# First attention with the values stationary: one kernel, one change to how probabilities meet values

## The chip, the cores and the metric

The kernel runs on one core of a Trainium2 chip (trn2). TensorE (PE in the profile) multiplies matrices, VectorE (DVE) and ScalarE (ACT) do elementwise work and read the products out of PSUM, GpSimd (POOL) fills constants and does the indirect DMAs, and SyncE (SP) issues the other DMAs. The metric is the device time of one execution in microseconds (us).

## The reference

Two layers are applied to `x` of shape 32 x 64 x 512. The change lies in the first attention of layer 0, so that part is shown; the rest follows in one line each.

```python
# layer 0: attention with 16 heads of 32, causal, over S = 64 tokens, in 32 independent sequences
q, k, v = proj(x, Wq), proj(x, Wk), proj(x, Wv)
q = q * minimum(cond, 4.0)
scores = einsum('bhqd,bhkd->bhqk', q, k) / sqrt(32)
attn = softmax(where(causal, scores, min), axis=-1)
out = einsum('bhqk,bhkd->bhqd', attn, v)
y = einsum('bsd,ed->bse', out, Wo)
# layer 0: feed-forward, weights looked up in a table of 16 values
h = silu(y @ lut[gate_idx].T) * (y @ lut[up_idx].T)
x = x + h @ lut[down_idx].T
# layer 1: a LoRA-adapted projection, then attention and a gated MLP over 8 selected tokens of each sequence
x = x + L1_ffn(x @ W.T + lora(x))
```

## The kernel before

The 2048 tokens are worked in 8 chunks (`NCA`) of 256 tokens (`CA`), that is four sequences. A chunk has two halves `t` of 128 tokens, each with two sequences `j` of 64. The eight chunks are eight *turns* of a loop; each engine has its own program of a turn, written out by hand, and the engines meet at counted semaphores. What follows is turn `i` by engine.

**TensorE** (`turn`, L650): `scores(i)` (L597); `out_transposes(i-1)` (L629); `keys(i+1)` (L565); `out_project(i-1)` (L640); `queries(i+1)` (L565 again); `prob_transposes(i)` (L606); `values(i+1)` (L586); `attend(i)` (L618). So while the softmax of chunk `i` is made elsewhere, TensorE projects the next chunk and multiplies the last one by Wo. Each of the three projections is 48 or 24 matmuls, since a float32 product is made of three single-pass products of a high and a low part. The attention's own matmuls are plain float32, and each of those shows as two MATMUL records in the trace.

`scores` multiplies 64 queries, stationary, by a block-diagonal copy of the keys, `kbd`, so that four heads come out side by side; 16 matmuls fill banks 0 to 3 of PSUM, with query rows of sequence `j` on partitions 64j to 64j+63. Two heads of probabilities are transposed at a time. Then `attend` takes the transposed probabilities of one sequence (64 columns) as stationary operand and moves a block-diagonal copy of the values, `vbd`, past it: 32 matmuls of 64 moving columns a turn. The product stands in banks 6 and 7 with queries on partitions, is multiplied by 1/rowsum by DVE into `oN`, is turned by eight transposes into banks 4 and 5, and split by ACT and DVE into the high and low part `oT` that the projection by Wo needs.

**ScalarE** (`turn`, L1031): waits for the scores, then the high part of `oT` (`split_out`, L1020); copies the keys into `kbd` (`copy_keys`, L981, 16 copies); exponentials (L1009); copies of the projected output (L1028), the queries (L987), the transposed probabilities (`copy_prob`, L1014); the high part of the chunk after next (L1003); in odd turns the high part of a weight table (L963); then, once `attend(i)` is through, the next values into `vbd` (`copy_values`, L997, eight copies).

**VectorE** (`turn`, L1424): `normalise(i-1)` (L1407); scale and mask (L1380); the low part of `oT` (`split_out`, L1415); row maxima and their subtraction (L1387, L1390); row sums and reciprocals (L1398, L1401); the low part of the chunk after next (L1350). Between these stand *units* of another job, the look-up of the feed-forward weights (`lut_units`, lines 1255 to 1327), some ten instructions a turn.

**PSUM**: banks 0 to 3 hold scores and then transposed probabilities; banks 4 and 5 hold values, transposed outputs and projected outputs in turn; banks 6 and 7 hold keys, queries and the attention's product in turn. In the eighth turn VectorE and ScalarE also make the first quarter of the feed-forward's input (`split_y(0)`), ahead of the last output's split. Behind the eighth turn follow the last output transposes and projection, and then the feed-forward (L706).

Of the kernel before, what the change touches and what calls it, by code (L numbers as in the profile page):

```python
# [27 lines left out]
P = 128  # L28
# [34 lines left out]
def adaln_ffn_kernel(nc, xT, w0, idx, lut, cond, causal, w1, aT, bmT, tokens_adapter, adapter_of_row, scalings,  # L63
# [3 lines left out]
    with ctx:  # L67
# [45 lines left out]
        vbd = at("vbd", o, [BC, NH0 // 2, 2 * HD0], F32); o += 8192  # L113
        w_raw = [at(f"w_raw{n}", w_at, [KD, D], F32) for n, w_at in enumerate((K1 + 4 * SLOT, K1 + SLOT, o, o + 8192))]
        prob = at("prob", o, [NP_, NH0, S], F32); o += 8192
        probT = at("probT", o, [NP_, NH0 // 2, P], F32); o += 8192
        oN = at("oN", o, [NP_, D], F32); o += 4096
# [162 lines left out]
        o_normed = sem("o_normed")  # L280
        ot_done = sem("ot_done")
# [243 lines left out]
        def _(pool):  # L525
# [5 lines left out]
            nc.gpsimd.memset(vbd[:, :, :, :], 0.0).then_inc(zeroed, 1)  # L531
# [25 lines left out]
        def _(pe):  # L557
# [44 lines left out]
            def prob_transposes(c):  # L602
                for t in range(NP_):
                    pe.wait_ge(exped, 2 * c + t + 1)
                    for m in range(NH0 // 2):
                        mm = nc.tensor.transpose(PS[:, 2 * t + m // 4, (m % 4) * P:(m % 4 + 1) * P],  # L606
                                                 prob[:, t, 2 * m:2 * m + 2, :].rearrange("p a b -> p (a b)"),
                                                 ident[:, :])
                    mm.then_inc(pt_done, 1)

            def attend(c):
                pe.wait_ge(q_copied, 2 * min_next(c) + 2)
                pe.wait_ge(v_copied, 2 * c + 2)
                for t in range(NP_):
                    pe.wait_ge(pt_copied, 2 * c + t + 1)
                    for j in range(2):
                        for m in range(NH0 // 2):
                            mm = nc.tensor.matmul(PS[64 * j:64 * j + 64, 6 + t, m * 64:(m + 1) * 64],  # L618
                                                  probT[:, t, m, 64 * j:64 * j + 64], vbd[:, 2 * t + j, m, :],
                                                  start=True, stop=True, skip_group_check=True)  # L620
                    mm.then_inc(pv_done, 1)

            def out_transposes(c):
                if not (isinstance(c, int) and c == NCA - 1):
                    pe.wait_ge(v_copied, 2 * c + 4)
                for t in range(NP_):
                    pe.wait_ge(o_normed, 2 * c + t + 1)
                    for e in range(KD):
                        mm = nc.tensor.transpose(PS[:, 4 + t, e * P:(e + 1) * P], oN[:, t, e * P:(e + 1) * P], ident[:, :])  # L629
                    mm.then_inc(ot_done, 1)  # L630

            def out_project(c):
                pe.wait_ge(ot_hi, 2 * c + 2)
                pe.wait_ge(ot_lo, 2 * c + 2)
# [15 lines left out]
            def turn(i, first=False, last=False):  # L650
                scores(i)
                if not first:
                    out_transposes(i - 1)
# [30 lines left out]
            out_transposes(NCA - 1)  # L684
# [265 lines left out]
        def _(act):  # L950
# [60 lines left out]
            def copy_prob(c):  # L1011
                for t in range(NP_):
# [44 lines left out]
            act.wait_ge(zeroed, 2)  # L1057
# [15 lines left out]

            split_y(0)
            split_out(NCA - 1)
# [176 lines left out]
        def _(dve):  # L1252
# [150 lines left out]
            def normalise(i):  # L1403
                for t in range(NP_):
                    dve.wait_ge(pv_done, 2 * i + t + 1)
                    dve.wait_ge(soft, SOFT * i + 7 + t)
                    nc.vector.tensor_tensor(oN[:, t, :].rearrange("p (h d) -> p h d", d=HD0),  # L1407
                                            PS[:, 6 + t, :].rearrange("p (h d) -> p h d", d=HD0),
                                            rowinv[:, t, :].unsqueeze(2).to_broadcast([P, NH0, HD0]),
                                            ALU.mult).then_inc(o_normed, 1)  # L1410

            def split_out(i):
                for t in range(NP_):
                    dve.wait_ge(ot_hi, 2 * i + t + 1)
                    nc.vector.tensor_tensor(oT[1][:, :, t * P:(t + 1) * P],  # L1415
                                            PS[:, 4 + t, :].rearrange("p (e q) -> p e q", e=KD),
# [7 lines left out]
            def turn(i, first=False, last=False, split=True):  # L1424
                u = turn_unit[i]
                early = 0 if i in begun_in_turn or last else 2
                if not first:
                    normalise(i - 1)
                    lut_units(u, early)
                    u += early  # L1430
                scale_and_mask(i)
                if not first:
                    split_out(i - 1)
                subtract_max(i)
                lut_units(u, early // 2)
                u += early // 2
                sums(i)
                lut_units(u, turn_unit[i + 1] - u)
# [424 lines left out]
```

## Time and profile before

| | |
|---|---|
| median of 3 runs | 977.41 us (976.68 to 979.3) |
| the profiled execution, its own time | 980.19 us |
| its span | 978.2 us |
| TensorE busy in the span | 898.4 us, 92% |
| VectorE, ScalarE busy | 669.0 us, 351.3 us |
| mean granted TensorE clock | 0.966 |

A *line* such as L618 is that line of the kernel. A timeline or chain row gives the start in the span, how long the group took from first start to last end, the engine, the line, the operation and how many instructions; in brackets stands how long the engine had been idle and what released it. A PE record lasts longer than its share of the engine, because matmuls are pipelined: the number of records over the busy time gives their pace.

### The profile page before, as it was taken

The page shows a single profiled execution, that of the slowest core. Times are in us where ns is not written, and L with a number is a line of the kernel's source. Part 1 is how long each engine was busy: PE and PEld are TensorE (multiplying, and loading weights), DVE is VectorE, ACT ScalarE, POOL GpSimd, SP SyncE. Part 2 cuts the span into 40 slices and gives each one's busy share as a digit, 9 for nine tenths or more (in the row PEclk, how much of TensorE's full clock was granted, in tenths as well). Part 3 has the DMA queues.
Part 4 walks back from the last instruction along what each step waited for, and adds up shares of the span by engine and source line. Part 5 has one row for each costly group of instructions (what it writes and reads, how often), then busy time and mean ns, then how long its engine had stood idle before and what let it go on. Part 6 is the DMA issues. An engine that isn't in the chain of part 4 may idle for free.

```text
span 978.2 us, 13146 instructions
## 1 busy us (share of the span) xinstructions
PE 898.4 (92%) x5190; PEld 753.9 (77%) x5190; DVE 669.0 (68%) x814; ACT 351.3 (36%) x673; POOL 11.9 (1%) x15
## 2 busy tenths in 40 slices
PE   3789999999979999999997999999997599796997
PEld 3689999999967788788886888888786244685996
DVE  5487967959762988888886887534444375676664
ACT  5347646664452221221211122222221011574553
POOL 2000000000000000000000000000000100000000
PEclk9999999999988999999998999999999699998999
DMA  7002011111054210010000100003634703621000
GB/s 269 22 2 76 22 59 40 41 38 38 22 167 151 103 32 16 17 33 0 32 17 17 31 19 22 34 0 148 233 115 171 322 1 129 257 87 44 1 0 21
DMA packets 23747, 69.62 MB, mean 71 GB/s; under 512 B 2848, under 2 KB 11424, under 8 KB 21152
## 3 DMA queue, kind: packets, MB, share of 16 engines
q1 hardware_dynamic: 23232, 67.59, 18.9%
q0 software_dynamic: 480, 1.57, 0.4%
q8 instruction: 21, 0.34, 0.1%
q14 instruction: 14, 0.11, 0.0%
HBM read 56.05 MB, written 13.11 MB: 71 GB/s over the span
## 4 chain that ended last, share of the span: by engine, by line
PE 86%; DVE 5%; ACT 4%; DMA 3%; issue 2%; POOL 0%; SPq 0%; DVEq 0%; ACTq 0%
PE PS L706 23%; PE PS L724 11%; PE PS L565 9%; PE PS L834 6%; PE PS L640 5%; PE PS L919 5%; PE PS L586 4%; PE PS L772 4%; PE PS L597 3%; PE PS L618 2%; PE PS L931 2%; PE PS L882 2%; DMA h_dram<-h_tile 1%; PE PS L606 1%; ACT kbd L981 1%
## 5 line engine op out<-in xcount | busy, mean ns | idle before, releaser
L706 PE MATMUL PS<-ys,wtabA 128*128 (+1 forms) x576 | 136.7, 394 | 6.9 <-DVE wtabA L1338 5.1
L706 PEld LDWEIGHTS PS<-ys,wtabA 128*128 128x128 f32 x576 | 109.4, 190 | 30.8 <-issue 7.1
L565 PE MATMUL PS<-xs,w_sb 128*128 128x256 f32 x768 | 100.5, 293 | 23.3 <-DVE xs L1350 16.6
L565 PEld LDWEIGHTS PS<-xs,w_sb 128*128 128x128 f32 x768 | 98.1, 201 | 24.0 <-issue 20.5
L1084 ACT ACTIVATE sg<-PS 128x512 f32<-128x512 f32 x44 | 26.3, 599 | 212.6 <-PE PS L706 212.6
L706 PE MATMUL PS<-ys,wtabB 128*128 (+1 forms) x384 | 89.7, 389 | 0.0
L706 PEld LDWEIGHTS PS<-ys,wtabB 128*128 128x128 f32 x384 | 72.1, 188 | 15.0
L1472 DVE TENSOR_TENSOR hf<-sg,PS 128x512 f32<-128x512 f32 x44 | 30.5, 693 | 65.1 <-ACT sg L1084 37.1
L724 PE MATMUL PS<-hs,wtabA 128*128 128x512 f32 x288 | 69.2, 389 | 0.0
L724 PEld LDWEIGHTS PS<-hs,wtabA 128*128 128x128 f32 x288 | 54.1, 188 | 11.2
L1255 DVE TENSOR_SCALAR spare<-bit,lut_diff,lut_sb 128x1536 int32<-128x1536 int32 x55 | 58.7, 1090 | 0.0
L640 PE MATMUL PS<-oT,w_sb 128*128 128x256 f32 x384 | 52.6, 302 | 4.3 <-DVE oT L1415 4.3
L640 PEld LDWEIGHTS PS<-oT,w_sb 128*128 128x128 f32 x384 | 51.7, 211 | 4.9 <-issue 3.0
L981 ACT COPY kbd<-PS 32x256 f32<-32x256 f32 x128 | 46.6, 364 | 22.7 <-PE PS L565 21.2
L919 PEld LDWEIGHTS PS<-h2s,gus 128*128 128x128 f32 x384 | 49.9, 199 | 4.2 <-issue 3.0
L919 PE MATMUL PS<-h2s,gus 128*128 128x256 f32 x384 | 50.4, 290 | 2.7 <-issue 2.7
L1461 DVE TENSOR_TENSOR x<-PS,x 128x2048 f32<-128x2048 f32 x16 | 36.7, 2292 | 22.3 <-PE PS L724 22.3
L1090 ACT CAST hs<-hf 128x512 fp32r<-128x512 f32 x44 | 27.3, 621 | 64.6 <-DVE hf L1472 41.2
L772 PE MATMUL PS<-w_sb,x1s 128*128 128x512 f32 x192 | 48.0, 399 | 0.0
L724 PE MATMUL PS<-hs,wtabB 128*128 128x512 f32 (+1 forms) x192 | 46.3, 390 | 0.2 <-DVE hs L1482 0.2
L586 PE MATMUL PS<-w_sb,xs 128*128 128x512 f32 x192 | 45.6, 393 | 0.0
L724 PEld LDWEIGHTS PS<-hs,wtabB 128*128 128x128 f32 (+1 forms) x192 | 36.0, 188 | 8.1 <-issue 0.6
(206 smaller groups left out, 1472.6 us busy)
## 6 DMA issues: line engine op xcount, KB each, us to landing
idx_raw<-in_idx SPq DMA_DIRECT2D x22, 384.0 KB, 3.1
w_raw<-in_w SPq DMA_DIRECT2D x5, 1024.0 KB, 6.6
xr<-in_xT SPq DMA_DIRECT2D x8, 512.0 KB, 3.7
y_dram<-yc SPq DMA_DIRECT2D x8, 512.0 KB, 3.2
y_raw<-y_dram SPq DMA_DIRECT2D x4, 1024.0 KB, 9.1
x<-in_xT SPq DMA_DIRECT2D x1, 4096.0 KB, 16.2
wq_sb<-in_wq SPq DMA_DIRECT2D x2, 2048.0 KB, 7.8
h_dram<-h_tile SPq DMA_DIRECT2D x16, 256.0 KB, 2.0
```

The costliest lines, as they stand in the source:

```text
L565: mm = nc.tensor.matmul(out, w_sb[w][a][:, k, e * P:(e + 1) * P], xs[b][:, k, :], start=(n == 0), stop=(n == 3 * KD - 1))
L586: mm = nc.tensor.matmul(PS[:, 4 + t, :], xs[a][:, k, t * P:(t + 1) * P], w_sb[2][b][:, k, :], start=(n == 0), stop=(n == 3 * KD - 1))
L640: mm = nc.tensor.matmul(out, w_sb[3][a][:, k, e * P:(e + 1) * P], oT[b][:, k, :], start=(n == 0), stop=(n == 3 * KD - 1))
L706: mm = nc.tensor.matmul(PS[:, 4 + 2 * p + q, :], w[a][:, q * D + k * P:q * D + (k + 1) * P], ys[b][:, k, bass.ds(c * CF, CF)], start=(n == ...
L724: mm = nc.tensor.matmul(PS[:, d, :], w[a][0:rows, 2 * D + d * P:2 * D + (d + 1) * P], hs[b][0:rows, p, :], start=(f == 0 and n == 0), stop ...
L772: nc.tensor.matmul(PS[:, t % 2, :], x1s[a][c % 2][:, k, t * P:(t + 1) * P], w1_sb[b][:, k, :], start=(n == 0), stop=False)
L834: mm = nc.tensor.matmul(PS[:, m % 4, :], hT[:, k, sb * P:(sb + 1) * P], w[:, k, nt * 512:(nt + 1) * 512], start=(k == 0), stop=(k == KD - 1))
L919: mm = nc.tensor.matmul(PS[:, 4 + u, q * SEL:(q + 1) * SEL], gus[a][:, u, q * KD + k, :], h2s[b][:, k, :], start=(n == 0), stop=(n == 3 * ...
L981: ins = nc.scalar.copy(kbd[32 * h:32 * h + 32, e, :, h * S:(h + 1) * S], src)
L1255: return nc.vector.tensor_scalar(dst.bitcast(I32), bit3[:, :], lut_diff[:, j:j + 1], lut_sb[:, j:j + 1].bitcast(I32), ALU.bitwise_and, ALU ...
L1461: nc.vector.tensor_tensor(part, PS[:, 0:KD, :], part, ALU.add).then_inc(acc_added, 1)
L1472: nc.vector.tensor_tensor(hf[:, p, :], sg[:, p, :], PS[:, 5 + 2 * p, :], ALU.mult).then_inc(mul_done, 1)
```

## The change

The values become the stationary operand of `attend`, one head (32 columns) at a time, and the transposed probabilities move past them, as a block-diagonal tile of 128 columns, two sequences wide. The output stands with its features on partitions, so the eight output transposes and `oN` go. The row sum can't be divided out behind it any more, so DVE divides the probabilities before they are transposed. `copy_prob` writes the two diagonal blocks of `probT`, whose other blocks GpSimd zeroes once; `copy_values` is a plain copy. `split_out` reads banks 6 and 7, into which the next keys are projected, so its wait stands ahead of the keys.

```diff
@@ GpSimd
-            nc.gpsimd.memset(vbd[:, :, :, :], 0.0).then_inc(zeroed, 1)
+            pool.wait_ge(w_lo, 4)
+            nc.gpsimd.memset(probT[:, :, :, :], 0.0).then_inc(zeroed, 1)
@@ TensorE
             def prob_transposes(c):
                 for t in range(NP_):
-                    pe.wait_ge(exped, 2 * c + t + 1)
+                    pe.wait_ge(p_normed, 2 * c + t + 1)
...
-                    for j in range(2):
-                        for m in range(NH0 // 2):
-                            mm = nc.tensor.matmul(PS[64 * j:64 * j + 64, 6 + t, m * 64:(m + 1) * 64],
-                                                  probT[:, t, m, 64 * j:64 * j + 64], vbd[:, 2 * t + j, m, :],
-                                                  start=True, stop=True, skip_group_check=True)
+                    for h in range(NH0):
+                        mm = nc.tensor.matmul(PS[32 * (h % 4):32 * (h % 4) + 32, 6 + t, (h // 4) * P:(h // 4 + 1) * P],
+                                              v_sb[:, t, h * HD0:(h + 1) * HD0], probT[:, t, h, :],
+                                              start=True, stop=True, skip_group_check=True)
                     mm.then_inc(pv_done, 1)
...
-                for t in range(NP_):
-                    pe.wait_ge(o_normed, 2 * c + t + 1)
-                    for e in range(KD):
-                        mm = nc.tensor.transpose(PS[:, 4 + t, e * P:(e + 1) * P], oN[:, t, e * P:(e + 1) * P], ident[:, :])
-                    mm.then_inc(ot_done, 1)
...
             def turn(i, first=False, last=False):
                 scores(i)
                 if not first:
-                    out_transposes(i - 1)
+                    pe.wait_ge(ot_hi, 2 * i)
+                    pe.wait_ge(ot_lo, 2 * i)
                 if not last:
                     keys(i + 1)
@@ ScalarE
-                    for j in range(2):
-                        for h in range(2):
-                            src = PS[64 * j:64 * j + 64, 4 + t, :].rearrange("p (m h d) -> p m h d", h=2, d=HD0)[:, :, h, :]
-                            ins = nc.scalar.copy(vbd[64 * h:64 * h + 64, 2 * t + j, :, h * HD0:(h + 1) * HD0], src)
-                    ins.then_inc(v_copied, 1)
+                    nc.scalar.copy(v_sb[:, t, :], PS[:, 4 + t, :]).then_inc(v_copied, 1)
...
             def copy_prob(c):
...
-                    nc.scalar.copy(probT[:, t, :, :].rearrange("p a b -> p (a b)"),
-                                   PS[:, 2 * t:2 * t + 2, :].rearrange("p a b -> p (a b)")).then_inc(pt_copied, 1)
+                    for h in range(2):
+                        for j in range(2):
+                            src = PS[64 * h:64 * h + 64, 2 * t:2 * t + 2, :].rearrange("p a (m j q) -> p (a m) j q", j=2, q=S)
+                            dst = probT[64 * j:64 * j + 64, t, :, j * S:(j + 1) * S].rearrange("p (m h) q -> p m h q", h=2)
+                            ins = nc.scalar.copy(dst[:, :, h, :], src[:, :, j, :])
+                    ins.then_inc(pt_copied, 1)
 
             def split_out(c):
                 for t in range(NP_):
-                    act.wait_ge(ot_done, 2 * c + t + 1)
+                    act.wait_ge(pv_done, 2 * c + t + 1)
                     nc.scalar.copy(oT[0][:, :, t * P:(t + 1) * P],
-                                   PS[:, 4 + t, :].rearrange("p (e q) -> p e q", e=KD)).then_inc(ot_hi, 1)
+                                   PS[:, 6 + t, :].rearrange("p (e q) -> p e q", e=KD)).then_inc(ot_hi, 1)
...
+            split_out(NCA - 1)
             split_y(0)
-            split_out(NCA - 1)
             copy_y(NCA - 1)
@@ VectorE
             def normalise(i):
                 for t in range(NP_):
-                    dve.wait_ge(pv_done, 2 * i + t + 1)
                     dve.wait_ge(soft, SOFT * i + 7 + t)
-                    nc.vector.tensor_tensor(oN[:, t, :].rearrange("p (h d) -> p h d", d=HD0),
-                                            PS[:, 6 + t, :].rearrange("p (h d) -> p h d", d=HD0),
-                                            rowinv[:, t, :].unsqueeze(2).to_broadcast([P, NH0, HD0]),
-                                            ALU.mult).then_inc(o_normed, 1)
+                    nc.vector.tensor_tensor(prob[:, t, :, :], prob[:, t, :, :],
+                                            rowinv[:, t, :].unsqueeze(2).to_broadcast([P, NH0, S]),
+                                            ALU.mult).then_inc(p_normed, 1)
...
                 if not first:
-                    normalise(i - 1)
-                    lut_units(u, early)
-                    u += early
+                    split_out(i - 1)
                 scale_and_mask(i)
-                if not first:
-                    split_out(i - 1)
                 subtract_max(i)
-                lut_units(u, early // 2)
-                u += early // 2
+                lut_units(u, early)
+                u += early
                 sums(i)
+                normalise(i)
                 lut_units(u, turn_unit[i + 1] - u)
...
+            split_out(NCA - 1)
             split_y(0)
-            normalise(NCA - 1)
-            split_out(NCA - 1)
```

TensorE's program from the second half of `attend(0)` into the first turn of the loop, before. (In all these rows the names are those of the code with a buffer number behind, the line is that of the kernel the row belongs to, and the sizes are those of the output's partitions and columns.)

```order
L618 MATMUL PS<-vbd,probT 64x64 [waits pt_copied]
L618 MATMUL PS<-vbd,probT 64x64 x15
L681 UNCONDITIONAL_BRANCH
L681 ISA
L597 MATMUL PS<-kbd,qT 64x256 [waits k_copied,q_copied]
L597 MATMUL PS<-kbd,qT 64x256 x15
L625 ISA
L627 REGISTER_ALU [waits v_copied]
L629 MATMUL PS<-ident,oN 128x128 [waits o_normed]
L629 MATMUL PS<-ident,oN 128x128 x3
```

The same place in the changed kernel.

```order
L616 MATMUL PS<-probT,v_sb 32x128 [waits pt_copied]
L616 MATMUL PS<-probT,v_sb 32x128 x15
L671 UNCONDITIONAL_BRANCH
L671 ISA
L596 MATMUL PS<-kbd,qT 64x256 [waits k_copied,q_copied]
L596 MATMUL PS<-kbd,qT 64x256 x15
L571 REGISTER_ALU [waits ot_lo,ot_hi]
L564 MATMUL PS<-xs_76,w_sb_0_71 128x256 [waits x_lo,x_hi]
```

The transposes between scores and keys are gone, and both halves of the split output are waited for there, where they were waited for only ahead of the projection (L640).

VectorE's program of turn 2, from its first instruction to the reciprocals, before.

```order
L1407 TENSOR_TENSOR oN<-PS,rowinv 128x512 [waits soft,pv_done] x2
L1255 TENSOR_SCALAR spare_68<-bit_63,lut_diff,lut_sb 128x1536 [waits lut_seq]
L1306 COPY_PREDICATED wsumA<-bit_66,spare_67 128x1536 [waits lut_seq]
L1380 SCALAR_TENSOR_TENSOR prob<-PS,beta,mask 128x1024 [waits pt_done,s_done]
L1380 SCALAR_TENSOR_TENSOR prob<-PS,beta,mask 128x1024
L1415 TENSOR_TENSOR oT_92<-PS,oT_91 128x4x128 [waits ot_hi] x2
L1387 TENSOR_REDUCE rowmax<-prob 128x16 [waits soft] x2
L1390 TENSOR_TENSOR prob<-prob,rowmax 128x1024 [waits soft] x2
L1309 COPY_PREDICATED whalfA<-bit_65,spare_68 128x1536 [waits lut_seq]
L1398 TENSOR_REDUCE rowsum<-prob 128x16 [waits exped] x2
L1401 RECIPROCAL rowinv<-rowsum 128x16 [waits soft] x2
```

And in the changed kernel, from the first instruction of turn 2 to the division.

```order
L1406 TENSOR_TENSOR oT_91<-PS,oT_90 128x4x128 [waits ot_hi] x2
L1373 SCALAR_TENSOR_TENSOR prob<-PS,beta,mask 128x1024 [waits pt_done,s_done]
L1373 SCALAR_TENSOR_TENSOR prob<-PS,beta,mask 128x1024
L1380 TENSOR_REDUCE rowmax<-prob 128x16 [waits soft] x2
L1383 TENSOR_TENSOR prob<-prob,rowmax 128x1024 [waits soft] x2
L1248 TENSOR_SCALAR spare_68<-bit_63,lut_diff,lut_sb 128x1536 [waits lut_seq]
L1299 COPY_PREDICATED wsumA<-bit_66,spare_67 128x1536 [waits lut_seq]
L1391 TENSOR_REDUCE rowsum<-prob 128x16 [waits exped] x2
L1394 RECIPROCAL rowinv<-rowsum 128x16 [waits soft] x2
L1399 TENSOR_TENSOR prob<-prob,rowinv 128x1024 [waits soft] x2
```

The low part of the output moved ahead of scaling and masking, and the division moved behind the sums, over 128x1024 elements instead of 128x512.

ScalarE's copies of a turn behind the queries, before.

```order
L1014 COPY probT<-PS 128x1024 [waits pt_done] x2
L1003 CAST xs_76<-xr 128x1024 [waits x_in,v_done]
L963 CAST wtabA_57<-wsumA 128x1536 [waits lut_seq]
L997 COPY vbd<-PS 64x8x32 [waits v_done,pv_done]
L997 COPY vbd<-PS 64x8x32 x3
L997 COPY vbd<-PS 64x8x32 [waits v_done]
```

And in the changed kernel.

```order
L1007 COPY probT<-PS 64x8x64 [waits pt_done]
L1007 COPY probT<-PS 64x8x64 x3
L990 CAST xs_76<-xr 128x1024 [waits x_in,v_done]
L954 CAST wtabA_57<-wsumA 128x1536 [waits lut_seq]
L985 COPY v_sb<-PS 128x512 [waits v_done,pv_done]
L985 COPY v_sb<-PS 128x512 [waits v_done]
```

The probabilities take eight copies instead of two (the first two of these rows stand twice), the values two instead of eight; the order is the same.

## Rows read from the trace of the kernel before

**Rows 1.** Two stretches: PE, PEld, DVE, ACT, POOL busy, granted clock, DMA, GB/s.

```profile
60.00:267.00 207.00, 207.00 (x1855) 192.55 (x1854) 166.39 (x159) 114.59 (x223) 0.00 (x0) 1.00 0.13 40
267.00:305.00 38.00, 29.14 (x233) 27.04 (x231) 18.14 (x19) 16.50 (x25) 0.00 (x0) 0.78 0.32 108
```

**Rows 2.** The chain that ended last, turn 4: start, length, engine and line.

```profile
174.01 1.02 PE PS L629 x8
175.03 5.75 PE PS L565 x48
...
194.05 5.46 PE PS L586 x24
199.51 3.16 PE PS L618 x61
...
206.30 1.02 PE PS L629 x8
```

**Rows 3.** Groups by line and shape, 60 to 260 us: busy, mean ns.

```profile
L597 PE MATMUL PS<-kbd,qT 128*64 128x256 f32 x192 | 23.1, 381 | 0.0
L618 PE MATMUL PS<-vbd,probT 128*64 128x64 f32 x384 | 20.4, 225 | 0.0
...
L1390 DVE TENSOR_TENSOR prob<-prob,rowmax 128x1024 f32<-128x1024 f32 x12 | 14.1, 1224 | 0.0
...
L987 ACT COPY qT<-PS 128x512 f32<-128x512 f32 x14 | 8.2, 587 | 30.5 <-PE PS L565 30.5
```

**Rows 4.** The same view, TensorE, 770 to 835 us.

```profile
L834 PE MATMUL PS<-wk_sb,hT 128*128 128x512 f32 x32 | 14.4, 592 | 0.0
```

**Rows 5.** Timeline of turn 4, ScalarE and VectorE.

```profile
174.69 1.08 ACT L1020 CAST oT<-PS 128x512 fp32r<-128x512 f32 x2 [1.07 <-PE PS L629]
...
177.79 1.27 DVE L1415 TENSOR_TENSOR oT<-PS,oT 128x512 fp32r<-128x512 f32 x2
...
187.61 0.39 DVE L1401 RECIPROCAL rowinv<-rowsum 128x16 f32<-128x16 f32 x2
...
193.21 1.94 ACT L1014 COPY probT<-PS 128x1024 f32<-128x1024 f32 x2 [0.29 <-PE PS L606]
```

**Rows 6.** Timeline of the start: constants, first values, first turn.

```profile
1.43 3.50 POOL L530 MEMSET kbd<- 128x4096 f32 x1
...
41.08 1.50 ACT L997 COPY vbd<-PS 64x256 f32<-64x256 f32 x4 [1.21 <-PE PS L586]
...
42.79 3.67 PE L597 MATMUL PS<-kbd,qT 128*64 128x256 f32 x32 [1.75 <-issue]
...
46.40 6.01 PE L565 MATMUL PS<-xs,w_sb 128*128 128x256 f32 x48
...
55.68 7.45 PE L565 MATMUL PS<-xs,w_sb 128*128 128x256 f32 x48 [3.28 <-ACT kbd L981]
```

**Rows 7.** Timeline of the eighth turn and what follows it.

```profile
267.27 3.62 PE L597 MATMUL PS<-kbd,qT 128*64 128x256 f32 x31
...
274.75 8.66 PE L640 MATMUL PS<-oT,w_sb 128*128 128x256 f32 x48 [2.83 <-DVE oT L1415]
...
285.47 3.38 PE L618 MATMUL PS<-vbd,probT 128*64 128x64 f32 x64 [0.32 <-ACT probT L1014]
...
286.13 1.49 ACT L963 CAST wtabC<-wsumC 128x1536 fp32r<-128x1536 f32 x1
...
287.64 1.76 DVE L1338 TENSOR_TENSOR wtabC<-wsumC,wtabC 128x1536 fp32r<-128x1536 f32 x1 [5.90 <-ACT wtabC L963]
...
291.65 1.28 DVE L1407 TENSOR_TENSOR oN<-PS,rowinv 128x512 f32<-128x512 f32 x2
...
295.85 8.41 PE L640 MATMUL PS<-oT,w_sb 128*128 128x256 f32 x48 [1.49 <-DVE oT L1415]
```

**Rows 8.** A shorter wait of TensorE, in the timeline.

```profile
697.94 0.63 PE L766 MATMUL PS<-ident,x 128*128 128x128 f32 x4 [2.10 <-DVE out_tile L1565]
```

**Rows 9.** Busy time and granted clock (PEclk) around that wait.

```profile
694.00:700.00 6.00, 3.90 (x20) 3.00 (x19) 3.20 (x7) 1.44 (x3) 0.00 (x0) 1.00 0.52 195
```

More of the change, by code:

```diff
@@ L112, in adaln_ffn_kernel @@
         kbd = at("kbd", o, [KD, BC, 4 * S], F32); o += 16384
-        vbd = at("vbd", o, [BC, NH0 // 2, 2 * HD0], F32); o += 8192
+        v_sb = at("v_sb", o, [NP_, D], F32); o += 4096
         w_raw = [at(f"w_raw{n}", w_at, [KD, D], F32) for n, w_at in enumerate((K1 + 4 * SLOT, K1 + SLOT, o, o + 8192))]
         prob = at("prob", o, [NP_, NH0, S], F32); o += 8192
-        probT = at("probT", o, [NP_, NH0 // 2, P], F32); o += 8192
-        oN = at("oN", o, [NP_, D], F32); o += 4096
+        probT = at("probT", o, [NP_, NH0, P], F32); o += 16384
         oT = [at(f"oT{i}", o + 4096 * i, [KD, CA], F32R) for i in range(2)]; o += 8192
@@ L279, in adaln_ffn_kernel @@
         pv_done = sem("pv_done")
-        o_normed = sem("o_normed")
-        ot_done = sem("ot_done")
+        p_normed = sem("p_normed")
         ot_hi = sem("ot_hi")
@@ L615, in attend, with out_project @@
                     pe.wait_ge(pt_copied, 2 * c + t + 1)
-                    for j in range(2):
-                        for m in range(NH0 // 2):
-                            mm = nc.tensor.matmul(PS[64 * j:64 * j + 64, 6 + t, m * 64:(m + 1) * 64],
-                                                  probT[:, t, m, 64 * j:64 * j + 64], vbd[:, 2 * t + j, m, :],
-                                                  start=True, stop=True, skip_group_check=True)
+                    for h in range(NH0):
+                        mm = nc.tensor.matmul(PS[32 * (h % 4):32 * (h % 4) + 32, 6 + t, (h // 4) * P:(h // 4 + 1) * P],
+                                              v_sb[:, t, h * HD0:(h + 1) * HD0], probT[:, t, h, :],
+                                              start=True, stop=True, skip_group_check=True)
                     mm.then_inc(pv_done, 1)
-            def out_transposes(c):
+            def out_project(c):
                 if not (isinstance(c, int) and c == NCA - 1):
                     pe.wait_ge(v_copied, 2 * c + 4)
-                for t in range(NP_):
-                    pe.wait_ge(o_normed, 2 * c + t + 1)
-                    for e in range(KD):
-                        mm = nc.tensor.transpose(PS[:, 4 + t, e * P:(e + 1) * P], oN[:, t, e * P:(e + 1) * P], ident[:, :])
-                    mm.then_inc(ot_done, 1)
-            def out_project(c):
-                pe.wait_ge(ot_hi, 2 * c + 2)
-                pe.wait_ge(ot_lo, 2 * c + 2)
                 for e in range(KD):
@@ L683, in _ @@
             turn(NCA - 1, last=True)
-            out_transposes(NCA - 1)
+            pe.wait_ge(ot_hi, 2 * NCA)
+            pe.wait_ge(ot_lo, 2 * NCA)
             out_project(NCA - 1)
@@ L1011, in copy_prob @@
             def copy_prob(c):
+                if c == 0:
+                    act.wait_ge(zeroed, 2)
                 for t in range(NP_):
                     act.wait_ge(pt_done, 2 * c + t + 1)
-                    nc.scalar.copy(probT[:, t, :, :].rearrange("p a b -> p (a b)"),
-                                   PS[:, 2 * t:2 * t + 2, :].rearrange("p a b -> p (a b)")).then_inc(pt_copied, 1)
+                    for h in range(2):
[4 more added lines that the diff above has]
+                    ins.then_inc(pt_copied, 1)
             def split_out(c):
                 for t in range(NP_):
-                    act.wait_ge(ot_done, 2 * c + t + 1)
+                    act.wait_ge(pv_done, 2 * c + t + 1)
                     nc.scalar.copy(oT[0][:, :, t * P:(t + 1) * P],
-                                   PS[:, 4 + t, :].rearrange("p (e q) -> p e q", e=KD)).then_inc(ot_hi, 1)
+                                   PS[:, 6 + t, :].rearrange("p (e q) -> p e q", e=KD)).then_inc(ot_hi, 1)
             def copy_y(c, stored=True):
@@ L1055, in turn @@
                     convert(2 * begun_in_turn[i + 1])
-            act.wait_ge(zeroed, 2)
+            act.wait_ge(zeroed, 1)
             copy_keys(0, 0)
@@ L1415, in split_out @@
                     nc.vector.tensor_tensor(oT[1][:, :, t * P:(t + 1) * P],
-                                            PS[:, 4 + t, :].rearrange("p (e q) -> p e q", e=KD),
+                                            PS[:, 6 + t, :].rearrange("p (e q) -> p e q", e=KD),
                                             oT[0][:, :, t * P:(t + 1) * P].bitcast(F32), ALU.subtract).then_inc(ot_lo, 1)
```

## The prediction

> **What bounds the kernel now.** I read the stages first [rows 1]: from 60 to 267 us, seven turns less the first one's start, TensorE is busy all the time at the full clock, VectorE 166 us of the 207 and ScalarE 115. In the eighth turn and behind it, 267 to 305 us, it is busy 29 of 38 us at a mean clock of 0.78. Then I read the chain of waits for a turn [rows 2]: every piece is TensorE's own, one turn takes 206.30 - 174.01 = 32.3 us, and no other engine stands in it. So what counts in the middle turns is TensorE's own work, and any wait that the change puts into it. Last I read prices by line and shape [rows 3, 4] and the timelines of a turn, the start and the end [rows 5 to 7].
>
> **What the matmul rows say of pace.** A full-width float32 record of 512 moving columns takes 14.4/32 = 0.45 us [rows 4], so 256 columns would take about 0.22 us. The scores' records, of 256 columns on 64 output columns, take 23.1/192 = 0.12 us [rows 3]: the two column halves of the array, used in turn, work side by side. `attend` takes 20.4/384 = 0.053 us for 64 moving columns [rows 3], about an eighth of 0.45: its eight matmuls in a row go to the same half, and nothing overlaps.
>
> **The attention's product, -1.0 us a turn.** There are still 32 matmuls, 64 records, a turn, now with 128 moving columns: 0.45/4 = 0.11 us each if alone, 7.2 us a turn. Consecutive heads go to four different quarters of the array. Bounds: if nothing overlaps, 7.2 us; if two at a time do, as in the scores, 3.5 us; if all four do, 1.75 us. The two-tile row is the nearest, and there the overlap is complete (0.12 against 0.22), so I go near the full end, but not to it, since both records of a matmul go to one quarter and the next three matmuls have to be queued past them: 2.1 us. Before, the time from attend's first record (199.51) to the end of the scores (206.30) is 6.8 us [rows 2]; the scores alone took 3.67 us [rows 6]. After, 2.1 + 3.67 + 0.1 for the change from quarters to halves, where the old pieces overlapped a little, is 5.9: -0.95, times seven turns, **-6.7 us**.
>
> The measured speedup that the Trainium skill gives for packing three column tiles of 32 is 2.38 (TensorE: Matmul & The Clock Gate, Part 3: Packing small matmuls), which would be about 3.2 for four, and the product an estimated 2.2 us a turn; the scores' rows, with two tiles, agree with a speedup near the number of tiles. The skill also says that changing the tiling mode, not only the tile, drains the engine (TensorEngine Tiling (Array Packing), Key Properties), which speaks against a tile of 32 between tiles of 64: by that rule seven drains come in where scores used to start beside attend's last records; the chain shows that overlap at present, as TensorE's pieces there leave no gap.
>
> **The transposes and the new wait, +1.3 us a turn.** Eight output transposes go: 1.02 us a turn in the chain [rows 2]. In their place TensorE, once the scores are through, waits for both halves of the split output, because the keys are projected into the banks where it stands. And ScalarE doesn't begin the split before the scores are done (`act.wait_ge(s_done, i + 1)` stands ahead of `split_out`), though the product is ready some 3.6 us earlier. So there stand in line: ScalarE's two casts, 1.08 us [rows 5]; VectorE's second subtraction, which ends 0.59 + 1.27 = 1.9 us after ScalarE's start (its first waits for the first cast, which I price as the like copy of 0.59, and its two take 1.27 [rows 3, 5]); and about 0.15 us for the signals. That is 2.05 us against 0.75 from the end of the scores to the keys' first weights before (an estimate: the transposes' 1.02 less a quarter, since a piece of the chain starts where the last record before it ends, and the engine has by then begun the next). **+1.3 us** times the six turns 1 to 6 is **+7.8 us**. Behind the waiting instruction TensorE's whole turn is queued, and all others wait for that. The bounds: 1.1 (only the casts) less 0.75 is +0.3, and with VectorE late by one look-up unit, +3.
>
> **The clock, +1.4 us.** Six new waits of 2.05 us. After waits of 3.28 and 2.83 us the clock fell: the projection behind them took 7.45 us where the same took 6.01 [rows 6], and 8.66 where the chain has 5.75 for as many [rows 2, 7]. After one of 2.10 it didn't [rows 8, 9]. Mine lie at the short edge, so I take one fall of six, at 7.45 - 6.01 = 1.44. The bounds are none and six.
>
> **What is hidden.** The division costs VectorE two 128x1024 products, 1.22 us each as that of the maxima [rows 3], less the 1.28 that the two of 128x512 take [rows 7]: +1.1 us a turn, of (207 - 166)/6.4 turns = 6.4 us idle [rows 1]. It is new on the way to the transposes, though. In turn 4 the reciprocals ended at 188.0, 14.0 us after the scores [rows 2, 5], behind exponentials that wait for ScalarE's key copies; those now start 1.3 later with the keys, so the division ends near 14.0 + 1.3 + 2.4 = 17.7. TensorE comes to the transposes 2.05 + three projections of 5.75 = 19.3 us after the scores. So 1.6 us of cover are left, less in odd turns, where ScalarE has a conversion ahead; with the cover gone, each us late is a us of the turn. ScalarE's eight copies of 64x512 instead of two of 128x1024 take some 8 x 0.52 = 4.2 us (0.59 for one alone, 1.08 for two of the same length [rows 3, 5]) instead of 1.94, and lie under the values' projection of 5.46 us [rows 2, 5]. It gets 1.9 us back from the values (twice 1.50 for eight copies, now 1.08 for two [rows 5, 6]), also off the path. The memset of `probT`, 3.5 us as that of `kbd`, which is as large [rows 6], runs near 30 us; the first copy into it comes near 63.
>
> **Start and end.** Turn 0's scores wait for the last four value copies, 1.50 us [rows 6]; one copy of 0.59 takes their place: **-0.9 us**. In the eighth turn the product waits longer, since the division stands ahead of the transposes: the product ended 288.85 - 270.89 = 18.0 us after the scores, and I add 2.4 for the division and 2.3 for the longer copies, less 1.75 for the low part that is done before: 20.9 at the most. ScalarE's table cast of 1.49 begins ahead of that, when its last copy is done at about 19.0, VectorE's 1.76 follows on it, then the split's 1.28 [rows 7]: Wo's projection begins some 23.7 us after the scores. Before it was 295.85 - 270.89 = 25.0, with the first input quarter's split, the division and the transposes all ahead of it. **-1.3 us**, between -4 and +2, as the clock goes.
>
> **Sum:** -6.7 + 7.8 + 1.4 - 0.9 - 1.3 = +0.3, on the profiled execution's 980.2, which stands 2.8 above the median of 977.4: **977.7 us**, no change that can be told, since a measurement of this kernel tells about 0.3%, 2.9 us. Its own range is 974.7 to 980.3.
>
> **The rivals.**
> - *All four quarters overlap and the clock stays* (chance 0.19). 1.75 instead of 2.1 is 7 x 0.35 = 2.5, and 1.4 for the clock: 973.8 us. For it speaks how complete the overlap of the scores is; against it the waits' length.
> - *Only two records overlap, the other side* (0.15): both records of one matmul share a quarter, and if the engine looks one matmul ahead the product costs 3.5, that is 1.4 more than I take, times seven: 987.5 us, slower. It decides from a product of about 2.5 us a turn.
> - *The clock falls at every new wait* (0.14): 5 x 1.44 = 7.2 more: 984.9 us. For it speaks that 2.83 was enough, against it that 2.10 wasn't.
> - *VectorE is late* (0.09): the look-up units that follow the division end later by its 2.4 us, and in odd turns the table's low part (1.76 [rows 7]) stands between them and the next split. I have it done 1.2 us ahead of the scores' end. If not, its delay goes one to one into TensorE's wait, in up to three turns, and turns even ones if the exponentials shift: +3 to +6, 982 us.
> - *No overlap at quarter width* (0.02): 7.2 us, 5.1 more in seven turns: 1013 us.
> - The forecast as written has 0.41.
>
> **Chances.** Faster by over 0.3%: the first rival's 0.18 and a corner of the forecast, 0.05. Slower: 0.15 + 0.14 + 0.08 less what falls short of the bound, and the corner above, 0.36 in all. Within: 0.41. The range holds both nearest rivals' times: 972 to 988 us.
>
> **What would show it.** In the changed kernel's chain a turn's new piece of TensorE at the product of some 2.1 us for 64 records (3.5 or 7 for the rivals); a wait of some 2 us ahead of the keys in turns 1 to 6 that ends with VectorE's low part, where that of the output stands right behind ScalarE's; no wait at the transposes of probabilities in turns 1 to 6; a granted clock near 1.00 from 60 to 260 us, with one dip. A turn would be 32.3 - 0.95 + 1.3 = 32.65 us long. I am wrong if the product's records don't overlap beyond two, if the clock dips in most turns, or if VectorE doesn't come to the split in time.

## The result: 0.6% slower, with a clock that fell behind five of six new waits

| | before | changed |
|---|---|---|
| median of 5 runs | 977.41 us | 983.76 us (982.97 to 985.39) |
| profiled execution, its own time | 980.19 us | 984.36 us |
| span | 978.2 us | 982.5 us |

The ratio is 1.0061, with a 95% interval of 1.0045 to 1.0077: 6 us slower, between 4.4 and 7.5. That is inside the stated range, 972 to 988 us, but not in the 974.7 to 980.3 of the forecast itself. The place where it came out is that of the third rival, 984.9 us, which had a chance of 0.14.

The same two stretches as in [rows 1], in the changed kernel (PE, PEld, DVE, ACT, POOL busy, granted clock, DMA share, GB/s):

```profile
60.00:267.00 207.00, 193.16 (x1720) 175.98 (x1720) 166.15 (x156) 118.20 (x223) 0.00 (x0) 0.96 0.12 40
267.00:305.00 38.00, 27.23 (x263) 23.00 (x262) 24.29 (x22) 19.62 (x29) 0.00 (x0) 0.83 0.32 108
```

TensorE, which had been busy for all 207 us, is now idle for 14 of them, and the mean clock of the stretch is 0.96 instead of 1.00. The end of the stage, where the clock was 0.78, is a little better, 0.83. Over a whole execution the mean granted clock was 0.958 to 0.961 in all five of the changed kernel, so the profiled one, 0.959, stands for them.

The chain of one turn, as in [rows 2]:

```profile
170.48 1.88 PE PS L616 x64
172.36 3.63 PE PS L596 x32
175.99 0.02 issue
176.02 0.59 ACT oT L1013
176.61 0.02 issue
176.63 0.52 DVE oT L1406
177.16 0.08 issue
177.24 0.69 DVE oT L1406
177.93 0.34 issue
178.28 7.49 PE PS L564 x48
185.77 5.76 PE PS L629 x48
```

The product (L616) takes 1.88 us. Behind the scores (L596) the chain leaves TensorE: a cast on ScalarE, two subtractions on VectorE, signals, 2.29 us in all. ScalarE's second cast doesn't show, since it runs beside the first subtraction. Then the keys (L564) take 7.49 us for the work that took 5.75 [rows 2]; at full pace a projection behind a wait takes 5.98, since no record before it covers its start. The 48 matmuls behind them (L629) are back at 5.76.

The six waits of the changed kernel, in the timeline of TensorE (the bracket has the idle time ahead of the row and what ended it):

```profile
77.75 5.99 PE L564 MATMUL PS<-xs,w_sb 128*128 128x256 f32 x48 [2.31 <-DVE oT L1406]
...
110.26 7.48 PE L564 MATMUL PS<-xs,w_sb 128*128 128x256 f32 x48 [2.31 <-DVE oT L1406]
...
144.26 7.49 PE L564 MATMUL PS<-xs,w_sb 128*128 128x256 f32 x48 [2.31 <-DVE oT L1406]
...
178.28 7.49 PE L564 MATMUL PS<-xs,w_sb 128*128 128x256 f32 x48 [2.31 <-DVE oT L1406]
...
212.29 7.49 PE L564 MATMUL PS<-xs,w_sb 128*128 128x256 f32 x48 [2.31 <-DVE oT L1406]
...
246.30 7.47 PE L564 MATMUL PS<-xs,w_sb 128*128 128x256 f32 x48 [2.31 <-DVE oT L1406]
```

All are 2.31 us long. Behind the first the projection runs at full pace, 5.99 us; behind the other five it takes 7.48 us, 1.5 more. A turn is 178.28 - 144.26 = 34.0 us long, where it was 32.3.

The parts that were to be hidden, by shape, 60 to 260 us, as in [rows 3]:

```profile
L1007 ACT COPY probT<-PS 64x512 f32<-64x512 f32 x48 | 27.9, 582 | 2.3 <-PE PS L605 1.8
...
L1399 DVE TENSOR_TENSOR prob<-prob,rowinv 128x1024 f32<-128x1024 f32 x12 | 14.1, 1216 | 0.0
```

The division costs 1.22 us each, as priced, and the eight copies of a turn 8 x 0.58 = 4.7 us. In the middle turns neither ends a wait of TensorE.

The end of the stage, as in [rows 7]:

```profile
290.65 3.67 PE L605 MATMUL PS<-ident,prob 128*128 128x128 f32 x16 [4.63 <-DVE prob L1399]
295.15 1.93 PE L616 MATMUL PS<-probT,v_sb 128*32 128x128 f32 x32 [0.83 <-ACT probT L1007]
297.44 1.67 PE L616 MATMUL PS<-probT,v_sb 128*32 128x128 f32 x32 [0.35 <-ACT probT L1007]
302.02 7.49 PE L629 MATMUL PS<-oT,w_sb 128*128 128x256 f32 x48 [2.91 <-DVE oT L1406]
```

Here the division is bare: 4.63 us of idle TensorE ahead of the transposes. Wo's last projection still starts 302.02 - 277.98 = 24.0 us after the scores, one less than the 25.0 before.

### The profile page after: what moved, and what is told of

The parts are those of the page before. It is cut to its first block, busy times and chain, and to the rows that moved or that the text cites. A ratio compares the mean times of both kernels' runs of the same rounds, so it can differ in the third digit from the quotient of the medians.

```text
span 982.5 us, 12990 instructions
## 1 busy us (share of the span) xinstructions
PE 887.9 (90%) x5126; PEld 738.3 (75%) x5126; DVE 678.3 (69%) x814; ACT 357.3 (36%) x673; POOL 14.1 (1%) x15
## 3 DMA queue, kind: packets, MB, share of 16 engines
q1 hardware_dynamic: 23232, 67.59, 18.7%
## 4 chain that ended last, share of the span: by engine, by line
PE 83%; DVE 7%; ACT 4%; DMA 3%; issue 2%; POOL 0%; SPq 0%; DVEq 0%; ACTq 0%
PE PS L697 23%; PE PS L715 11%; PE PS L564 10%; PE PS L825 6%; PE PS L910 5%; PE PS L585 4%; PE PS L629 4%; PE PS L763 4%; PE PS L596 3%; PE PS L922 2%; PE PS L873 2%; PE PS L605 1%; PE PS L616 1%; DMA h_dram<-h_tile 1%; ACT kbd L972 1%
## 5 line engine op out<-in xcount | busy, mean ns | idle before, releaser
L564 PE MATMUL PS<-xs,w_sb 128*128 128x256 f32 x768 | 108.3, 307 | 37.3 <-DVE xs L1343 16.9
L564 PEld LDWEIGHTS PS<-xs,w_sb 128*128 128x128 f32 x768 | 105.9, 216 | 40.6 <-issue 37.1
L715 PEld LDWEIGHTS PS<-hs,wtabA 128*128 128x128 f32 x288 | 54.1, 188 | 11.2
L629 PE MATMUL PS<-oT,w_sb 128*128 128x256 f32 x384 | 49.0, 289 | 5.0 <-DVE oT L1406 2.9
L629 PEld LDWEIGHTS PS<-oT,w_sb 128*128 128x128 f32 x384 | 48.1, 198 | 5.6 <-issue 3.1
```

The costliest lines, as they stand in the source:

```text
L564: mm = nc.tensor.matmul(out, w_sb[w][a][:, k, e * P:(e + 1) * P], xs[b][:, k, :], start=(n == 0), stop=(n == 3 * KD - 1))
L629: mm = nc.tensor.matmul(out, w_sb[3][a][:, k, e * P:(e + 1) * P], oT[b][:, k, :], start=(n == 0), stop=(n == 3 * KD - 1))
L715: mm = nc.tensor.matmul(PS[:, d, :], w[a][0:rows, 2 * D + d * P:2 * D + (d + 1) * P], hs[b][0:rows, p, :], start=(f == 0 and n == 0), stop ...
```

## The experiments

The runs of the kernel before beside these had a median of 979.3 us, so ratios are compared, not times. The changed kernel stands at 1.0061.

### The wait taken away

ScalarE splits the last output before it waits for the scores. Nothing else moves.

```diff
             def turn(i, first=False, second=False, last=False, split=True):
-                act.wait_ge(s_done, i + 1)
                 if not first:
                     split_out(i - 1)
+                act.wait_ge(s_done, i + 1)
```

> ScalarE splits the last output before it waits for the scores instead of behind them; nothing else differs from the changed kernel. My theory (the wait of 2.31 us ahead of the keys exists only because ScalarE starts its casts behind the scores, and five of the six waits also pull the clock down for the projection behind): six waits less is 13.9 us, five falls less is 5 x 1.5 = 7.5 us, so 983.8 - 21.4 = 962.4 us, within 2.5, with no wait over 0.5 us ahead of the keys and the clock at 1.00 between 60 and 265 us. The rival (the wait was cover for the division, which now becomes the bound): TensorE waits some 1.5 us ahead of the probability transposes in each turn instead, and the time is 970 to 975 us.

Measured: ratio 0.9852 (0.9833 to 0.9871), 21 thousandths below the changed kernel, which is 20.4 us; the theory wanted 21.4. Two of the six waits in its timeline of TensorE:

```profile
136.46 5.98 PE L564 MATMUL PS<-xs,w_sb 128*128 128x256 f32 x48 [0.43 <-DVE oT L1406]
...
167.26 5.98 PE L564 MATMUL PS<-xs,w_sb 128*128 128x256 f32 x48 [0.60 <-DVE oT L1406]
```

The waits are 0.43 to 0.60 us, a little over what I had expected at most, and every projection of keys takes 5.98. The transposes of probabilities wait nowhere in the middle turns, so the rival, that the wait had covered the division, falls. A turn is 30.7 us long. The six waits still add up to 3.0 us, so 10.8 of 13.9 are gone, and with 7.5 for the clock that is 18.3 us; the two profiled executions differ by 18.7.

### The wait left, the idle time filled

```diff
                 if not first:
+                    if not last:
+                        pe.wait_ge(v_copied, 2 * i + 2)
+                        for n in range(16):
+                            nc.tensor.matmul(PS[:, 4, 0:CA], w_sb[1][0][:, 0, 0:P], w_sb[1][0][:, 1, 0:CA],
+                                             start=True, stop=True, skip_group_check=True)
                     pe.wait_ge(ot_hi, 2 * i)
                     pe.wait_ge(ot_lo, 2 * i)
```

> The changed kernel with the wait ahead of the keys left as it is, but TensorE multiplies 16 times (128x256, single pass, about 0.12 us each, into a bank that is overwritten later) between the scores and that wait in turns 1 to 6; the products are thrown away. My theory, that the falls of the clock are caused by the idle 2.3 us: the clock stays at 1.00 and the keys' projection takes 6.0 instead of 7.5 us in five turns, 983.8 - 7.5 = 976.3 us, within 1.5, though TensorE does more work. The rival, that the slow projection comes from something else (operands just written, or the change from 64-column to 128-column tiles): no gain, 983.8 us or a little more.

Measured: ratio 0.9982 (0.9971 to 0.9994), 7.9 thousandths below the changed kernel, 7.7 us. TensorE does 96 matmuls more, its wait ends no earlier, and the kernel is faster. Its chain:

```profile
168.65 3.60 PE PS L596 x32
172.25 2.11 PE PS L645 x16
174.36 0.20 issue
174.57 5.98 PE PS L564 x48
```

From the scores' end to the keys it is 2.31 us as before, but the keys take 5.98, in this turn and in the five others. The interval and that of the changed kernel don't meet. This parts the two costs of the wait: 7.7 us are the clock's, and they go when the idle time is filled. The rival falls too: the filling matmuls are now the ones that follow the change from 64-column tiles, and they take 2.11 / 16 = 0.13 us each, about what they were priced at.

### Half of it filled

The same with eight matmuls.

```diff
-                        for n in range(16):
+                        for n in range(8):
```

> The changed kernel with 8 instead of 16 thrown-away multiplications ahead of the wait in turns 1 to 6 (see e2_filled_wait), so that some 1.2 us of idle TensorE are left. My theory (2.3 us of idle are just enough to bring the clock down, as 2.10 us in the trace before were not): no fall, the same time as with 16, ratio 0.998. The rival (any idle at this place brings it down in part of the turns): between 0.998 and 1.006.

Measured: ratio 0.9977 (0.9965 to 0.9989), no different from sixteen. The fourth of the six places in its timeline:

```profile
175.00 5.98 PE L564 MATMUL PS<-xs,w_sb 128*128 128x256 f32 x48 [1.16 <-DVE oT L1411]
```

With 1.16 to 1.24 us of idle time in each of the six places, the granted clock of 60 to 267 us is 1.00. But the theory that I wrote down, that 2.3 us are just enough to bring the clock down and 2.10 are not, doesn't hold: in the eighth turn of this same execution TensorE waits 2.06 us ahead of the projection by Wo, and that then takes 7.47 us.

### Four matmuls in a row on the same quarter

```diff
-                    for h in range(NH0):
+                    for h in [4 * (n % 4) + n // 4 for n in range(NH0)]:
```

> The changed kernel with the heads of attend taken in the order 0, 4, 8, 12, 1, 5, ..., so that four matmuls in a row go to the same quarter of the array; results are the same. If the short product of 1.88 us a turn comes from four quarters working side by side, the order destroys most of it: 64 records of 0.107 us in line are 6.9 us, less some overlap at the seven changes of quarter, so 5 to 6.5 us, and 983.8 + 7 x (3.1 to 4.6) = 1006 to 1016 us. The rival, that a record on 32 output columns is simply shorter than one on 128: the order changes nothing, 983.8 us.

Measured: ratio 1.0176 (1.0143 to 1.0208), 11.2 us over the changed kernel. The order counts, so a narrow record is not short by itself; but the size is about half of what I had expected. The chain has the product at

```profile
174.97 4.26 PE PS L616 x64
```

and the starts of its first records, in ns from the first, show why. Above stands the changed kernel's order, below this one's:

```
four quarters in turn: 0 6 13 20 | 133 140 146 153 | 242 249 256 262 | 351 358 365 371 | 461 ...
same quarter in a row: 0 133 242 351 461 466 570 601 679 710 788 819 | 928 934 1037 1067 ...
```

In the changed kernel four records start within 20 ns, and each next four 109 ns behind the last ones (the first step is 133). In this one a quarter's records also stand 109 ns apart, but the next quarter's first four begin beside the last four. A turn has eight rows of eight records, each row on one quarter, and seven borders between them with four pairs each. In line the 64 records would be 64 x 0.109 = 7.0 us; it is 4.26. I had expected too little overlap at the borders.

The product's 4.26 - 1.88 in seven turns is 16.7 us, more than the 11.2. The rest came back through the clock; the same six waits in this kernel's timeline:

```profile
79.00 5.98 PE L564 MATMUL PS<-xs,w_sb 128*128 128x256 f32 x48 [2.31 <-DVE oT L1406]
113.87 5.98 PE L564 MATMUL PS<-xs,w_sb 128*128 128x256 f32 x48 [2.31 <-DVE oT L1406]
148.78 7.46 PE L564 MATMUL PS<-xs,w_sb 128*128 128x256 f32 x48 [2.34 <-DVE oT L1406]
185.14 5.98 PE L564 MATMUL PS<-xs,w_sb 128*128 128x256 f32 x48 [2.31 <-DVE oT L1406]
220.02 5.98 PE L564 MATMUL PS<-xs,w_sb 128*128 128x256 f32 x48 [2.31 <-DVE oT L1406]
254.93 7.46 PE L564 MATMUL PS<-xs,w_sb 128*128 128x256 f32 x48 [2.34 <-DVE oT L1406]
```

Two falls instead of five, at waits that differ by 0.03 us at most: 3 x 1.5 = 4.5 us, and 16.7 - 4.5 = 12.2. In the eighth turn the last projection by Wo also runs at full pace, 5.99 us instead of 7.49.

### Two quarters in turn

```diff
-                    for h in range(NH0):
+                    for h in [4 * (n // 2 % 4) + n % 2 + 2 * (n // 8) for n in range(NH0)]:
```

> The changed kernel with the heads ordered so that only two quarters take turns (0 and 1 for eight matmuls, then 2 and 3), results the same. If each quarter streams at its own pace, two at a time, the product is 64 x 0.107 / 2 = 3.4 us instead of 1.88, about 3.2 with overlap at the three borders: 983.8 + 7 x 1.4 = 993.5 us. The rival, that the pace is set by how fast matmuls are issued and not by the quarters: no change, 983.8 us.

Measured: ratio 1.0076 (1.0055 to 1.0097), 1.5 us over the changed kernel, whose 1.0061 lies inside this interval, so the two can't be told apart. The product takes

```profile
172.98 2.42 PE PS L616 x64
```

that is 0.54 more a turn, 3.8 us in seven, where I had expected 1.4 a turn; five of six waits were followed by a fall again. The two profiled executions differ by 2.3 us; why it isn't 3.8 was not followed up. The miss in the product's size is the same as above: the next pair of quarters begins beside the last records of the pair before, and at many places of this order four records run at once.

### The old product with its halves in turn

The kernel before, with nothing of the change in it but this:

```diff
-                    for j in range(2):
-                        for m in range(NH0 // 2):
+                    for m in range(NH0 // 2):
+                        for j in range(2):
                             mm = nc.tensor.matmul(PS[64 * j:64 * j + 64, 6 + t, m * 64:(m + 1) * 64],
```

> The kernel before with one loop nest of attend turned inside out: the sequence j runs inside the pair of heads m, so consecutive matmuls go to the two halves of the array in turn; same matmuls, same results. My theory (each part of the array streams on its own, and the old order used one at a time): the 64 records take 1.7 to 1.8 us a turn instead of 3.2, so 7 x 1.45 = 10.1 us less: a ratio to the kernel before of 0.9897. The rival (records of 64 moving columns are already issued as fast as they can be, 0.05 us each, so that nothing is to be had without longer moving operands): ratio 1.000.

Measured: ratio 0.9905 (0.9889 to 0.9921), 9.3 us faster than before; 10.1 were expected. Its chain:

```profile
164.16 2.02 PE PS L618 x64
166.17 3.52 PE PS L597 x32
169.70 1.06 PE PS L629 x8
```

The product takes 2.02 instead of some 3.2 us a turn, where the change brings it to 1.88. So nearly all that the change wins at the product was there without it, by the order of one loop. What this order doesn't win are the eight transposes, 1.06 us here.

### The division left out

On the kernel with the early split; `normalise` isn't called, and the transposes wait for `exped`.

```diff
-                    pe.wait_ge(p_normed, 2 * c + t + 1)
+                    pe.wait_ge(exped, 2 * c + t + 1)
...
                 sums(i)
-                normalise(i)
```

> The kernel with the early split (e1_early_split) with the division by the row sums left out, and the transposes waiting for the exponentials: its output lacks that division. My theory (the division, 2.35 us of VectorE ahead of the transposes, lies under the projections in turns 1 to 6 and is bare only in the eighth turn): the transposes of the eighth turn start about 2.8 us earlier and nothing else changes, ratio 0.9852 - 0.0029 = 0.9823. The rival (it presses on every turn): 2.8 + 6 x 1 us or more, ratio 0.976.

Measured: ratio 0.9805 (0.9788 to 0.9821), 4.6 us under the early split where 2.8 were expected and at least 8.8 under the rival. The wait ahead of the transposes of the eighth turn, first in this kernel, then in the early split:

```profile
266.07 2.23 PE L605 MATMUL PS<-ident,prob 128*128 128x128 f32 x16 [0.88 <-ACT prob L996]
```

```profile
269.70 3.63 PE L605 MATMUL PS<-ident,prob 128*128 128x128 f32 x16 [4.71 <-DVE prob L1399]
```

TensorE waits 3.8 us less there. From the keys of one middle turn to those two turns later it is 198.28 - 137.13 = 61.15 us without the division and 197.89 - 136.46 = 61.43 with it, so by that some 0.8 us over all six middle turns. So the division is hidden in the middle turns to within that, and bare in the eighth, where I had sized it 1 us too small.

### The end of the stage, on top of the early split

In the eighth turn ScalarE and VectorE split the last output ahead of the weight table's parts, and VectorE makes the second half's four copies behind the division (signalled by `pt_last`), which TensorE waits for there.

```diff
+                if last:
+                    split_out(i)
                 if i - 1 in made_in_turn:
                     table_high(made_in_turn[i - 1])
...
-                for t in range(NP_):
+                for t in range(1 if c == NCA - 1 else NP_):
                     act.wait_ge(pt_done, 2 * c + t + 1)
...
```

The first cut stands in the turn of both engines; VectorE's copies, and the old calls of the split behind the loop, which go, are left out here.

> The kernel with the early split, and in the eighth turn the last output is split ahead of the table's high and low part (1.48 and 1.76 us) on ScalarE and VectorE, and VectorE makes the four probability copies of the second half. My theory (behind the eighth turn's product stand in line table cast, table subtraction, split, Wo's projection): Wo's last projection starts 1.7 us earlier, ratio 0.9852 - 0.0017 = 0.9835. The rival (the first input quarter or the table is then late for the feed-forward): no gain, 0.985 or more.

Measured: ratio 0.9811 (0.9794 to 0.9827), 4.0 us under the early split alone, where 1.7 were expected. Wo's last projection now takes 5.99 us instead of 8.54 and starts 1.5 us after the product instead of 2.75:

```profile
276.74 1.12 PE PS L620 x32
277.86 0.02 issue
277.88 0.59 ACT oT L1017
278.48 0.02 issue
278.50 0.70 DVE oT L1411
279.20 0.14 issue
279.34 5.99 PE PS L633 x48
```

Counted from the keys of the turn before (228.64 us in the early split, 229.37 here), the projection starts 2.4 us earlier: the product itself ends 1.2 earlier, by VectorE's copies, and the split's place in line gives another 1.2. That is 0.7 more than I had priced. The rest is again the clock, which I had left out: over the projection it is 1.00, and 0.66 in the early split. The time moved by less than these two together. What each half of the edit is worth by itself was not run. Of the versions that leave nothing out this is the fastest, 1.9% under the kernel before and 2.5% under the changed one.

## Why the prediction missed its own case, step by step

- **The product:** right in kind, a little small in size. From attend's start to the scores' end it is 175.99 - 170.48 = 5.51 us, 6.79 before: -1.28 a turn, -9.0 in seven, against -6.7 forecast (whose own terms, 6.79 less 2.1 + 3.67 + 0.1, give 0.92 a turn and not 0.95, so -6.4). I took 2.1 us for the 64 records; it is 1.88, full overlap of four quarters (16 x 0.109 = 1.75) with the ends. The rival that only two quarters overlap fell with the records' starts; the experiments with the order show that the overlap is complete because the heads change quarter every time.
- **The tiling mode's drain:** the rule of the Trainium skill (TensorEngine Tiling (Array Packing), Key Properties) that a change of the tiling mode drains the engine fits this trace, where no scores' record starts beside the product's last any more. The price is small: the first scores' record starts 0.20 us behind the product's last ones, where the product's own groups stand 0.109 apart, so 0.09 us a turn, the size of the 0.1 that I had put in. That it is a drain, and not something else that the change of tile brings, no run here parts.
- **The wait:** right in place and cause, a little short in length. It is 2.31 us where I had 2.05: the three pieces of ScalarE and VectorE are 0.59 + 0.52 + 0.69 = 1.80, as worked out but for 0.1, and the signals between them and behind are some 0.5 us, of which 0.34 stand behind VectorE's second subtraction, where I had 0.15 in all. In the sum it counts as 2.29 us in the chain instead of 1.02: with the keys' first record, 2.29 + 5.98 against 1.02 + 5.75, it is +1.5 a turn, +9.0 in six, against +7.8. It ends with VectorE's second subtraction, as worked out, and most of it goes when ScalarE starts earlier, which the early split shows. VectorE was never late: the wait is 2.31 us in all six turns.
- **The clock: the step that failed.** "I take one fall of six, at 7.45 - 6.01 = 1.44." A fall costs 1.5 us, as priced; there were five, +7.5 us instead of +1.4. I read waits of 2.83 and 3.28 us that were followed by a fall and one of 2.10 that was not, and put 2.05 below that edge. The wait is 2.31 us, in a gap between those rows of which the trace said nothing, and I took the harmless side of the gap. Nor is there an edge in length alone: other runs have waits of 2.05 us that were followed by a fall and one of 2.84 that was not (last section). The filled wait shows that the falls are the idle time's.
- **The start:** right. The first scores stood 1.75 us behind the values and now 0.83: -0.92, against -0.9.
- **The eighth turn:** from the scores' end to the feed-forward's first matmul 310.19 - 277.98 = 32.2 us, before 304.94 - 270.89 = 34.05: -1.8 against -1.3.
- **What was called hidden** was: division and copies end no wait of TensorE in the middle turns. The copies of 64x512 were priced too low, 0.58 us each and not 0.52, which cost nothing there.
- **Sum of the measured terms:** -9.0 + 9.0 + 7.5 - 0.9 - 1.8 = +4.8 us; with the rest of the program, which is 1.0 shorter (from the feed-forward's start on 672.3 us of span against 673.3), that is +3.8, and the profiled executions differ by 4.2.

The chance of 0.14 for the rival was too low for a rule that rested on one row on the harmless side.

## What to carry to other kernels

A wait in an engine-bound loop has two prices: its length, and what the clock takes from the work behind it. Here the second was nearly as large as the first, and filling the idle time with useless matmuls won it back. Of a stall like these of 2.3 us, look first at what stands in line ahead of the engine that ends it: here one instruction moved past one wait was worth 2.1%. And matmuls on parts of the array overlap fully only if their order changes the part every time: try the order of the loop before its operands.

## What the runs showed that I had not expected

- Four column quarters overlap fully: four records start within 20 ns and the next four 109 ns behind them, for 128 moving float32 columns each.
- Records for another part of the array start up to three records ahead of their place: in the order with four in a row, the first record of a new quarter (at 466 ns) starts ahead of the sixth, seventh and eighth of the quarter before (570, 679, 788). So orders that look serial still overlap at every border.
- The length of a wait doesn't say by itself whether the clock falls behind it. Waits of 2.31 us were followed by a fall in five of six turns; where the product was longer, in two of six (these two were 2.34); with two quarters, in five of six again. And in the eighth turn, ahead of the projection by Wo, the changed kernel, the order with two quarters and the old product with its halves in turn have these rows:

```profile
280.04 5.99 PE L629 MATMUL PS<-oT,w_sb 128*128 128x256 f32 x48 [2.05 <-ACT oT L1013]
...
283.08 7.48 PE L629 MATMUL PS<-oT,w_sb 128*128 128x256 f32 x48 [2.05 <-ACT oT L1013]
...
266.74 5.99 PE L640 MATMUL PS<-oT,w_sb 128*128 128x256 f32 x48 [2.84 <-DVE oT L1415]
```

  The same 2.05 us were harmless in the first and not in the second, and 2.84 us, about the length behind which the kernel before lost 2.7 us, were harmless. What decides stays open. No fall came behind the waits of the early split's middle turns, 0.6 us at most, nor behind the half-filled ones, 1.2 us.
